# Stage 1 of a two-layer graph kernel: VectorE turns every block of the adjacency matrix, and the products are plain f32

### What does this kernel compute?

```python
# x: (8192, 128), adj: (8192, 8192), h: (8192, 128), all f32
x = layernorm(x + 0.9 * (adj @ x) + 0.1 * h)      # stage 1
H = x @ W.T + b                                   # stage 2: graph attention over adj
e = leaky_relu(adj * (H @ a_s) + adj * (H @ a_r).T, 0.2)
att = softmax(where(adj > 0, e, -9e15), axis=1)
x = layernorm(x + att @ H)
```

### Which lines change?

VectorE turns all blocks. A group of 512 rows is taken in four parts of 128 rows (`HALVES` is 4, `HALF` is 128). The columns of adj are dealt out to four quarters of 32 partitions, and one load brings 128 rows x 8192 columns (4 MB) as four transfers with runs of 8 KB, into one of two slots. One VectorE instruction turns 16 blocks of 128 x 128 (128 x 2048 elements) into one of two buffers, and TensorE makes 16 plain f32 products of 128 moving columns with them. Splitting into `hi` and `lo` is gone, for adj and for x; x lies in a tile of its own in the order of the turned blocks. The sums of successive groups alternate between two PSUM banks. In stage 2 the second logits tile takes the place of the second slot.

```diff
-    JW = 512
-    RING = 4
-    TB = 5
-    LAG = 4
-    V_LOADS = 7 * LOADS // 16
...
     Q = 32
+    QUARTERS = P // Q
+    HALF = 128
+    HM = HALF // Q
+    QW = N // QUARTERS
+    LW = 2048
+    LOADS = QW // LW
+    HALVES = BANK // HALF
+    OB = 16
+    OPL = LW // (OB * Q)
+    OPH = LOADS * OPL
+    OPG = HALVES * OPH
+    SLOTS = 2
+    VT = 2
...
-            xl = sb("xl", [P, N], F32R, L0)
-            ah = sb("ah", [P, TB, BANK], F32R, L0)
-            al = sb("al", [P, TB, BANK], F32R, L0)
-            vt = sb("vt", [P, 2, BANK], F32, L0)
+            vt = sb("vt", [P, VT, OB, HALF], F32, L0)
...
                 def loads(g, before, odd):
+                    for s in range(HALVES):
+                        for l in range(LOADS):
+                            n = s * LOADS + l
+                            slot = n % SLOTS
+
+                            wait(sp, v_turned, op_before(g, (n - SLOTS + 1) * OPL))
+                            for q in range(QUARTERS):
+                                sp.dma_start(square_slot[q * Q:(q + 1) * Q, slot], adj_squares[g, s, l, q])\
+                                    .then_inc(slot_in[slot], 16)
+                            if before is None and s == 0:
+                                for i in range(l * OPL, (l + 1) * OPL):
                                     x_piece(i)
+                            if before is None and n == 1:
                                 weights()
...
-                def hi(g, k):
...
-                def lo(g, k):
...
+                def turn_squares(g, o):
+
+                    n, u = o // OPL, o % OPL
+                    slot = n % SLOTS
+                    if u == 0:
+                        dve.wait_ge(slot_in[slot], 16 * QUARTERS * (g * (LPG // SLOTS) + n // SLOTS + 1))
+
+                    wait(dve, multiplied, op_before(g, o - VT + 1))
+                    w = u * OB * Q
+                    dve.transpose(vt[:, o % VT].rearrange("p b (m r) -> p b m r", r=Q),
+                                  square_slot[:, slot, :, w:w + OB * Q].rearrange("p m (b r) -> p b m r", r=Q))\
+                        .then_inc(v_turned, 1)
...
-                def turn(g, k, odd):
...
+                def multiply(g, o, odd):
+                    s, l, u = o // OPH, o // OPL % LOADS, o % OPL
+                    if o == 0:
+
+                        wait(pe, prod_moved, g - 1)
+                    if isinstance(g, int) and g == 0 and s == 0:
+                        pe.wait_ge(x_in[l * OPL + u], 16 * QUARTERS)
+                    pe.wait_ge(v_turned, op_before(g, o + 1))
+                    for n in range(OB):
+                        blk = (l * OPL + u) * OB + n
+                        last = pe.matmul(ps[:, odd, s * HALF:(s + 1) * HALF], x_sq[:, blk, :], vt[:, o % VT, n, :],
+                                         start=(blk == 0), stop=(blk == NB - 1))
+                    last.then_inc(multiplied, 1)
...
-            t.append(sb("t1", [P, N], F32, L1))
```

More of the change, by code:

```diff
@@ L47, in gnn_kernel @@
     GROUPS = N // BANK
-    JW = 512
-    LOADS = N // JW
-    BPL = JW // P
-    RING = 4
-    TB = 5
-    TURN_BANKS = 4
-    LAG = 4
-    V_LOADS = 7 * LOADS // 16
[L57 to L71, removed]
-    Q = 32
+    Q = 32
+    QUARTERS = P // Q
[10 more added lines that the diff above has]
+    SLOTS = 2
+    LPG = HALVES * LOADS
+    assert LPG % SLOTS == 0 and OPL * OB * Q == LW
+    VT = 2
+    XPIECES = NB // OB
     assert GROUPS % 2 == 0
@@ L92, in gnn_kernel @@
     scratch = nc.dram_tensor("x1_scratch", (N, F), F32, kind="Internal").ap()
-    adj_groups = adj.rearrange("(g a p) j -> g p a j", a=SUB, p=P)
     adj_tiles = adj.rearrange("(t p) j -> t p j", p=P)
-    adj_squares = adj.rearrange("(g m r) (l q w) -> g l q r m w", m=BANK // Q, r=Q, q=P // Q, w=P)
-    x_squares = x.rearrange("(l q s r) f -> l q r s f", q=P // Q, s=JW // P, r=Q)
+    adj_squares = adj.rearrange("(g h m r) (q l w) -> g h l q r m w", h=HALVES, m=HM, r=Q, q=QUARTERS, w=LW)
+    x_squares = x.rearrange("(q k w) f -> q w k f", q=QUARTERS, w=Q)
     x_groups = x.rearrange("(g a p) f -> g p a f", a=SUB, p=P)
@@ L122, in gnn_kernel @@
         Haug = sb("Haug", [P, NB, HC])
-        a_ring = sb("a_ring", [P, RING * SUB * JW])
-        square_slot = a_ring[:, :].rearrange("p (s m w) -> p s m w", s=RING, m=BANK // Q)
+        a_ring = sb("a_ring", [P, SLOTS * HM * LW])
+        square_slot = a_ring[:, :].rearrange("p (s m w) -> p s m w", s=SLOTS, m=HM)
         with ExitStack() as place:
-            xh = sb("xh", [P, N], F32R, place)
-        t = [sb("t0", [P, N])]
+            x_sq = sb("x_sq", [P, NB, F], F32, place)
+        t = [sb("t0", [P, N]), a_ring[:, CHUNKS * CW:2 * CHUNKS * CW]]
         high = sb("high", [P, 2, CHUNKS])
-        load_slot = a_ring[:, :].rearrange("p (s a j) -> p s a j", s=RING, a=SUB)
-        chunk_slot = a_ring[:, 0:RING * CW].rearrange("p (s j) -> p s j", s=RING)
-        x_raw = Haug[:, :, :].rearrange("p b c -> p (b c)")[:, 0:N]
+        chunk_slot = a_ring[:, 0:CHUNKS * CW].rearrange("p (s j) -> p s j", s=CHUNKS)
         const_in = sem("const_in")
@@ L140, in gnn_kernel @@
         const_done = sem("const_done")
-        slot_in = [sem(f"slot_in{i}") for i in range(RING)]
-        chunk_in = [sem(f"chunk_in{i}") for i in range(RING)]
+        slot_in = [sem(f"slot_in{i}") for i in range(SLOTS)]
+        chunk_in = [sem(f"chunk_in{i}") for i in range(CHUNKS)]
         wt_turned = sem("wt_turned")
@@ L145, in gnn_kernel @@
         weights_done = sem("weights_done")
-        xh_done = sem("xh_done")
-        xl_done = sem("xl_done")
-        turned = sem("turned")
         v_turned = sem("v_turned")
-        hi_done = sem("hi_done")
-        lo_done = sem("lo_done")
         multiplied = sem("multiplied")
@@ L244, in gnn_kernel @@
             off0 = sb("off0", [P, SUB], F32, L0)
-            PROD, M0, M1, M2 = range(TURN_BANKS, TURN_BANKS + 4)
+            M0, M1, M2 = 5, 6, 7
             PER = SUB // 2
             heads_ps = ps[:, M0:M0 + 2, 0:PER * (D + 2)].rearrange("p b (a c) -> p b a c", a=PER)
[L251 to L266, removed]
+            MIX_AT, TURN_AT, ADD_AT, STATS_AT, MEANS_AT = 0, 1, 2, 2, 3
+            X1T_AT, HEADS_AT, HEADM_AT, RTURN_AT = 7, 8, 9, 10
+            WEIGHTS_AT = 3
             def groups(eng, group):
@@ L274, in groups, with op_before @@
                 group(GROUPS - 1, GROUPS - 2, 1)
-            WEIGHTS_AT = NB // 4
+            def op_before(g, o):
+                return g * OPG + o
             block = L0.enter_context(nc.Block())
@@ L281, in _ @@
             def _(sp):
-                xv = x.rearrange("(b p) f -> p b f", p=P)
                 def weights():
@@ L290, in x_piece @@
                 def x_piece(i):
[L292 to L297, removed]
-                def loads(g, before, odd):
[L300 to L305, removed]
+                    for q in range(QUARTERS):
+                        sp.dma_start(x_sq[q * Q:(q + 1) * Q, i * OB:(i + 1) * OB, :],
+                                     x_squares[q, :, i * OB:(i + 1) * OB, :]).then_inc(x_in[i], 16)
@@ new lines, in loads @@
+                def loads(g, before, odd):
+                    for s in range(HALVES):
[3 more added lines that the diff above has]
+                            wait(sp, v_turned, op_before(g, (n - SLOTS + 1) * OPL))
+                            for q in range(QUARTERS):
+                                sp.dma_start(square_slot[q * Q:(q + 1) * Q, slot], adj_squares[g, s, l, q])\
+                                    .then_inc(slot_in[slot], 16)
+                            if before is None and s == 0:
+                                for i in range(l * OPL, (l + 1) * OPL):
@@ L306, in loads @@
                                     x_piece(i)
-                                    met.append(i)
-                            if len(met) == 3:
+                            if before is None and n == 1:
                                 weights()
[L310 to L321, removed]
@@ L322, in _ @@
-                groups(sp, loads)
[L324 to L328, removed]
+                groups(sp, loads)
+                for c in range(CHUNKS):
+                    sp.wait_ge(v_turned, GROUPS * OPG - OPL)
                     sp.dma_start(chunk_slot[:, c], adj_tiles[0, :, c * CW:(c + 1) * CW]).then_inc(chunk_in[c], 16)
@@ L367, in _ @@
             def _(act):
[L368 to L374, removed]
                 def weights():
@@ L380, in weights, with move @@
                     act.copy(bias_wide[:, :], ps[:, M1, 0:D + 2]).then_inc(weights_done, 1)
-                def hi(g, k):
[L384 to L394, removed]
+                def move(g, odd):
+                    act.wait_ge(multiplied, op_before(g + 1, 0))
                     wait(act, prod_turned, g)
-                    act.mul(prod[:, :], ps[:, PROD], 1.0 - MIX).then_inc(prod_moved, 1)
```

(114 more changed lines are left out.)

### What does the profiler show before the change?

The page is one execution under the profiler, slowest core; times in us unless marked ns, Lnnn a source line. Parts: engine busy times, 40 slices in busy tenths (PEclk is TensorE's granted clock), DMA queues, the critical chain, the costliest instruction groups (busy, mean ns, idle before and its releaser), DMA issues.

```text
span 2934.8 us, 59319 instructions
## 1 busy us (share of the span) xinstructions
PE 2661.2 (91%) x21061; PEld 2411.9 (82%) x21061; DVE 2498.0 (85%) x3141; ACT 2019.8 (69%) x2115; POOL 568.1 (19%) x440
## 2 busy tenths in 40 slices
PE   6898989787989888869999999999999999999999
PEld 5677767676767666759999999999999999999998
DVE  6787878676878778789998999999999999999995
ACT  4555545454545545568888888888888888888885
POOL 0000000000000000013332233333223333322332
PEclk9999999899989999979999999999999999999999
DMA  9999999898999989944444444444444444444441
GB/s 242 234 245 227 240 209 249 202 226 204 252 227 232 236 198 240 239 164 179 179 173 165 157 163 176 178 172 171 176 161 161 170 179 178 172 170 165 167 165 72
DMA packets 367017, 566.14 MB, mean 193 GB/s; under 512 B 17424, under 2 KB 255120, under 8 KB 333968
## 3 DMA queue, kind: packets, MB, share of 16 engines
q1 hardware_dynamic: 358800, 541.19, 64.8%
q0 software_dynamic: 7936, 20.98, 2.2%
HBM read 553.72 MB, written 8.39 MB: 192 GB/s over the span
## 4 chain that ended last, share of the span: by engine, by line
PE 54%; issue 1%; ACT 0%; DVE 0%; POOL 0%; ACTq 0%; DVEq 0%; POOLq 0%
PE ps L921 32%; PE ps L911 12%; PE ps L912 6%; PE ps L909 4%; ACT pt L759 0%; DVE t L214 0%; DVE t L207 0%; DVE edge L806 0%; POOL o L743 0%; POOL out_x L746 0%; POOL rstd L740 0%; ACTq L180 0%; DVE y L836 0%; DVE st L841 0%; DVE shift L812 0%
## 5 line engine op out<-in xcount | busy, mean ns | idle before, releaser
L921 PE MATMUL ps<-Haug,pt 128*128 128x129 f32 x8192 | 1020.8, 277 | 23.3 <-ACT pt L759 23.3
L921 PEld LDWEIGHTS ps<-Haug,pt 128*128 128x128 f32 x8192 | 955.9, 191 | 30.9 <-ACT pt L759 26.4
L207 DVE SCALAR_TENSOR_TENSOR t<-r_wide,sr_cols,t 128x2048 f32<-128x2048 f32 x256 | 594.3, 2338 | 19.8 <-ACT t L201 10.0
L911 PE MATMUL ps<-ident,t 128*128 128x128 f32 x3072 | 569.0, 279 | 45.2 <-issue 31.4
L581 PE MATMUL ps<-ah,xh 128*128 128x512 f32 x1024 | 470.9, 460 | 93.3 <-DVE al L474 76.9
L388 ACT CAST ah<-ps 128x512 fp32r<-128x512 f32 x576 | 337.2, 586 | 313.6 <-PE ps L569 247.4
L912 PE MATMUL ps<-shift,edge 128*128 128x128 bf16 x3072 | 547.5, 220 | 0.0
L759 ACT ACTIVATE pt<-ps 128x1024 f32<-128x1024 f32 x384 | 393.7, 1025 | 187.4 <-PE ps L912 187.4
L201 ACT ACTIVATE t<-r_wide,leak_cols 128x2048 f32<-128x2048 f32 x256 | 512.4, 2003 | 1.1 <-PEq L221 1.1
L911 PEld LDWEIGHTS ps<-ident,t 128*128 128x128 f32 x3072 | 433.3, 141 | 81.2 <-issue 34.0
L214 DVE CUSTOM_DVE_ANT_0 t<-a_ring,t,high 128x2048 f32<-128x2048 f32 x192 | 450.1, 2344 | 11.1 <-DVE high L214 11.1
(11 more groups left out here) (73 smaller groups left out, 2402.5 us busy)
## 6 DMA issues: line engine op xcount, KB each, us to landing
a_ring<-in_adj SPq DMA_DIRECT2D x400, 1024.0 KB, 6.2
a_ring<-in_adj SPq DMA_DIRECT2D x448, 256.0 KB, 8.4
xg<-in_x POOLq DMA_DIRECT2D x16, 256.0 KB, 5.8
hg<-in_L_gnn_h POOLq DMA_DIRECT2D x16, 256.0 KB, 9.0
x_scratch<-x POOLq DMA_DIRECT2D x16, 256.0 KB, 8.1
x1r<-x_scratch POOLq DMA_DIRECT2D x64, 64.0 KB, 4.0
out_x<-o POOLq DMA_DIRECT2D x64, 64.0 KB, 3.8
Haug<-in_x SPq DMA_DIRECT2D x9, 256.0 KB, 6.6
```

Source lines behind the costliest of these rows:

```text
L207: dve.scalar_tensor_tensor(out=t[e][:, chunk(c)], in0=r_wide[:, chunk(c)], scalar=sr_cols[:, bass.ds(i, 1), 0], in1=t[e][:, chunk(c)], op0 ...
L911: pe.matmul(to, t[e][:, col:col + P], ident[:, :], is_transpose=True, start=True, stop=False)
L921: last = pe.matmul(ps[:, OUT + e, 0:HC], pt[:, q % 2, n * P:(n + 1) * P], Haug[:, blk, :], start=(blk == 0), stop=(blk == NB - 1))
```

### How long did it take before?

| | |
|---|---|
| measured time | 2940.88 us, median of 3 (2930.7 to 2945.61) |
| span of the profiled execution | 2934.8 us |
| PE, matrix products | 2661.2 us, 91% |
| PEld, weight loads | 2411.9 us, 82% |
| DVE (VectorE) | 2498.0 us, 85% |
| ACT (ScalarE) | 2019.8 us, 69% |
| HBM read | 553.72 MB |

### What was predicted before the run?

TensorE was to bound stage 1, transfers close behind: 939 us of products, 16 times about 2.5 and 16 times about 1.5 us, and about 35 us at the start make 1038 against 1259, so 220 less: 2,722 us (2,685 to 2,800).

### Did it help?

New time over old: 1.0347, so slower.

The changed kernel takes 3041.03 us (median; 3037.68 to 3044.22) against 2935.79 us of the kernel before on the same chips: a ratio of 1.0347, with a 95% interval of 1.0297 to 1.0397 (the bare quotient of the two medians is 1.0359). It was forecast at 2,722 us and got slower.

A forecast was written before the change was run, and what follows sets the result against it.

The forecast's parts named there:

- 14.7 us that were counted for TensorE: Stage 1, TensorE: 4096 plain f32 products at 229 ns each make 939 us, 14.7 us per 4 MB load.
- The other side: Stage 1 loads: filling only 32 partitions keeps 222 GB/s, 64 loads take 1210 us, kernel about 2,980 us; slower had 0.05.
- The sum: Stage 1: 939 us of products plus small products, turns held back and the start make 1038 us against 1259.
- the allowances for small products and turns held back: Stage 1: 16 times about 2.5 us for a group's small products, 16 times about 1.5 us for VectorE's other work.
- The last step of the sum: Whole kernel: stage 1's shortening takes 220 us away, the rest stays, giving 2,722 us.

### Why was the prediction wrong?

**The main cause.** Stage 1 of the changed kernel is bound by its transfers, and they run at 212 GB/s because each of them fills only 32 partitions, which all lie on one side of partition 64. With nothing changed but the partitions, all 128 in each transfer, the same 8 KB runs and the same bytes needed the DMA engines for only 70% of the time, and the kernel took 2710.88 us instead of 3041.03: 330 us hang on that alone.

**The step that failed.** The prediction took the rate from stage 2, where the DMA engines move 170 GB/s while they are busy for 46% of the time, worked out 370 GB/s when full, and gave that rate to the new loads because their runs are 8 KB as well. It took the run length for what slowed stage 1 before. But the transfers of stage 2 fill 128 partitions, and the new ones 32. At 370 GB/s a load of 4.2 MB takes 11.3 us; at the measured 212 GB/s it takes 19.8 us, far above the 14.7 us that were counted for TensorE. The place in the profile that could have warned: the kernel before kept its DMA engines 95% busy for 222 GB/s with two kinds of load mixed, one to 128 partitions with runs of 2 KB and one to 32 partitions with runs of 512 bytes. The mixed rate says nothing about one kind alone, and the prediction laid all of its slowness on the runs. The single packets of the same trace do part the two kinds, as said below.

**The other side was named, but with too small a chance.** The prediction said that the kernel takes about 2,980 us if transfers to 32 partitions stay at 222 GB/s in spite of long runs, and gave slower a chance of 0.05. That is what happened. Its price was about 60 us short: it counted 18.9 us per load, while a group took 83.1 us, which is 20.8 us per load, since the rate was 212 GB/s and the rows of x and h and the stored x1 share the engines; and the first group, with all of x to be loaded between the first and the second load, was moved out only at 126 us.

**Why slower, and not only no faster.** Before, 9 of 16 parts of adj came in transfers that fill 128 partitions, and the change moved these to 32 as well. That the long runs won back less than the narrow transfers cost shows in the two totals, 228 GB/s in stage 1 of the kernel before and 212 GB/s in that of the changed one:

```profile
100.00:1160.00 1060.00, 914.18 (x4861) 741.81 (x4860) 817.76 (x1469) 557.05 (x974) 65.42 (x98) 0.94 0.97 228
...
100.00:1300.00 1200.00, 962.57 (x7652) 945.97 (x7651) 571.65 (x442) 48.40 (x99) 58.11 (x100) 0.90 1.01 212
```

The packets of the same stretches divide it. Before, a packet of 512 bytes to 32 partitions took 44.3 ns (mean), which over 16 engines is 185 GB/s, and one of 2 KB to 128 partitions took 112.0 ns, 293 GB/s; now one of 8 KB to 32 partitions takes 622 ns, 211 GB/s. Worked out from these for the 16.8 MB of a group, the longer runs save 4.9 us on the 7 of 16 parts that were narrow already, and the other 9, which went from 128 partitions to 32, lose 12.5 us in spite of longer runs. That estimate of 7.6 us lost in a group stands beside 6.0 measured (83.1 less 77.1).

**Which partitions, not how many.** With every transfer filling partitions 0 to 63 or 64 to 127 the kernel took 3038.42 us and moved 212 GB/s, no better than with 32 partitions. With half of each load written to partitions 32 to 95, and the rest still 32 wide, it took 2822.88 us and moved 254 GB/s. There the 8 KB packets for partitions 32 to 95 took 309 ns each (median), as in the run with all 128 partitions in a transfer, and those for the edges 640 ns. So a transfer on one side of partition 64 gets about 212 GB/s here, and one that crosses to the other side about twice that while it runs.

The Trainium skill states this in SBUF — State Buffer, Door 1: The DMA port swizzle: partitions 0 to 31 reach 8 of 16 ports, for about 218 GB/s, and 0 to 63 reach no others. The 212 GB/s measured with 32 and with 64 partitions agree with it. The same page of the Trainium skill, under "Can I just issue two DMAs to hit both halves?", says that two transfers can't be joined to reach both halves, and the changed kernel, which sends quarters of both halves down one queue one after the other, agrees with its 212 GB/s. The Trainium skill also says there that only a transfer across all 128 partitions reaches all ports; the packets to partitions 32 to 95, as fast as those to all 128, differ from that, and the measurement decides.

**The rest of the sum held, in part by luck.** The sum put the end of stage 1 at 1038 us, with TensorE as its limit. With the transfers across 128 partitions the last group was moved out at 1041.05 us. A turn of 2048 columns took 2.30 us (at most 2.8 were counted). A plain f32 product took 225 ns (224 instructions, which are 112 products, in 25.18 us), where 229 ns were taken from stage 2. TensorE was then the limit, as forecast: busy for 287 of 300 us. That the total came within 3 us is partly luck. In that run groups took 60.5 us, but about every second one 66 to 68, with a gap of about 5 us in TensorE's work (4.80 us at 220 us) whose cause the trace does not name and which no term foresaw; the allowances for small products and turns held back happened to cover it. (The last step of the sum is 1 us off, too: 2940.88 less 220 is 2,721, not 2,722.) So what TensorE, VectorE and ScalarE gain by the change is real, and a transfer that takes longer than TensorE's work hides it.

**What it was not.** With 15 of 16 products left out the kernel still took 3010.36 us, and the transfers still moved 216 GB/s. TensorE's work, its clock and the waits that they cause account for no more than the 31 us between that and 3041.03. Having only two slots is no cause either: the run with transfers across 128 partitions had the same two and moved 279 GB/s.

### What carries over to other kernels?

A rate read in one stage belongs to that stage's shape of transfer: before it is used for another, compare the partitions that one transfer fills as well as the length of its runs. A layout that deals the data out to quarters of the partitions, one transfer each, pays half the rate here, and the longer runs did not win it back. Spread each transfer over both halves of the partitions, or make sure that the narrow transfers stay clear of the path that sets the end. No run here did the former with the data in the order that VectorE's turned squares need, so how much of the 330 us a kernel that keeps its sums can have is open. When the DMA engines show a full share at a low rate, look at the destination before blaming the source.

### What did the runs show of the hardware that was not expected?

The DMA engines show a share of 1.00 at 212 GB/s and 0.70 at 279 GB/s for runs of the same length: a full share says that the engines are occupied, not that they move what they can. A transfer of 64 partitions is as slow as one of 32 if both lie on one side of partition 64 (212 GB/s each), and its packets are as quick as those of 128 partitions if it lies across (309 ns each).

The granted clock of TensorE fell to 0.50, its lower level of 1.2 GHz, from 600 to 900 us of the run with one product of 16, where TensorE was busy for 60 of 300 us; in the changed kernel, busy for 247 of 300 us, it was 0.90. The pace did not depend on it: with one product of 16 a group took 81.8 us while the clock was 1.00 (up to 361 us) and 81.6 us after it had fallen (from 524 us on), as the loads set it.
